# Opening of a four-layer fp32 transformer block: chunk 0's residual in PSUM, ids from SBUF, halved normalisation, new weave

### What is the reference?

```python
# L0: adapter (256 -> 64 -> 256) and layer norm, weights by language id
h = relu(x @ W1[lang] + b1[lang]);  y = x + h @ W2[lang] + b2[lang]
x = x + layernorm(y) * gamma[lang] + beta[lang]
# L1: gated FFN (256 -> 1024 -> 256), an expert by type id and a shared one, mixed by a gate
e = (gelu(x @ Wi0[typ]) * (x @ Wi1[typ])) @ Wo[typ]
s = (gelu(x @ sWi0) * (x @ sWi1)) @ sWo
w = softmax(relu(concat(e[:, 0], s[:, 0]) @ g0) @ g1);  x = x + w[0] * e + w[1] * s
# L2: x = x + x @ W[subj].T + b[subj]
# L3: FFN (256 -> 1024 -> 256), shared and per-subject output columns
h = gelu(x @ W1 + b1);  x = x + concat(h @ W2 + b2, h @ We[subj] + be[subj])
```

### Which lines change?

Chunk 0 no longer loads its token-major copy of x: TensorE multiplies the feature-major x by the identity and sums it with the adapted products in PSUM (`l0_first`). The ids are brought to SBUF by one DMA, from which SyncE reads all but the first. Statistics are taken from PSUM tile by tile; ScalarE's square root, the reciprocal and the normalisation go by halves of the chunk. GpSimd adds beta for chunk 0. The warm-up products become 4 of 256 columns (8 of 128 before), and some zero products (`keep_busy`) stand between the others. The first up step of layer 1 takes its lower products last. The second half of chunk 1's adapted products and the hidden products of chunk 2 move from ahead of layer 1 into its first two steps; the rest of the weave is laid anew.

```diff
         l0_h_ps = [ps[:, n, 0:TPB * P] for n in (0, 4, 4, 5)]
+        l0_first = [ps[:, n, 0:D] for n in (2, 3, 6, 7)]
...
-            load_l0(0)
-            load_x_tok(0)
+            load_l0(0, sp.value_load(ids[0:1, LANG:LANG + 1], min_val=0, max_val=l0_c.shape[0] - 1))
             load_x(1)
-            tid = [sp.value_load(typ[:, 0:1], min_val=0, max_val=l1_e.shape[0] - 1)]
-            for u in range(SLOTS):
-                if u == SLOTS // 2:
-                    load_x_tok(1)
-                    load_l0(1)
-                    load_x(2)
...
+            sp.wait_ge(ids_landed, 16)
+            tid = [read_id(TYP, l1_e.shape[0])]
+            load_first(0)
+            load_first(1)
+            load_x_tok(1)
+            load_first(2)
+            load_l0(1, read_id(LANG + 1, l0_c.shape[0]))
+            load_x(2)
+            load_first(3)
...
+            pool.wait_ge(l0_h, 1)
+            pool.wait_ge(first_x, 1)
+            for k in range(KB):
+                pool.tensor_scalar(xs[:, 0, k], xs[:, 0, k], l0c[:, 0, L0_BETA + k:L0_BETA + k + 1], None,
+                                   ALU.add).then_inc(first_beta, 1)
             lower_halves(Q_E0, el, eh)
...
+            def keep_busy(n, cols=P):
+                for _ in range(n):
+                    pe.matmul(ps[:, 5, 0:cols], warm[:], warm[:, 0:cols], start=True, stop=True)
+
+            def first_tokens(tiles):
+                for n in tiles:
+                    for k in range(KB):
+                        mm = pe.matmul(l0_first[n][:, k * P:(k + 1) * P], xs[:, 0, k, n * P:(n + 1) * P], ident[:],
+                                       start=False, stop=False)
+                    if n == NT - 1:
+                        mm.then_inc(first_x, 1)
+
+            def first_adapted():
+                pe.wait_ge(one_row, 1)
+                for n in range(NT):
+                    pe.wait_ge(l0_relu, n // TPB + 1)
+                    pe.matmul(l0_first[n], h0[:, 0, n * P:(n + 1) * P], l0c[0:A + 1, 0, L0_W2:L0_W2 + D],
+                              start=False, stop=True).then_inc(first_a, 1)
...
+                    if c == 0:
+                        keep_busy(1, A)
...
-            WOVEN = {3: (l0_adapted, 2), 6: (l0_turn, 1), 8: (l0_turn, 2),
-                     NF + 2: (l0_hidden, 3), NF + 3: (l0_adapted, 3), NF + 6: (l0_turn, 3)}
+            WOVEN = {0: [(l0_adapted, 1, range(TPB, NT))], 1: [(l0_hidden, 2)], 3: [(l0_adapted, 2)], NF - 1: [(l0_turn, 1)],
+                     NF + 2: [(l0_turn, 2)], NF + 4: [(l0_hidden, 3)], NF + 5: [(l0_adapted, 3)], S1 - 1: [(l0_turn, 3)]}
 
             pe.wait_ge(warm_ready, 1)
-            for n in range(2 * NT):
-                pe.matmul(ps[:, 7, 0:P], warm[:], warm[:], start=True, stop=True)
+            for n in range(NT):
+                pe.matmul(l0_first[n], warm[:], warm[:, 0:1].to_broadcast([P, D]), start=True, stop=False)
+            pe.wait_ge(ident_ready, 1)
+            pe.wait_ge(x_landed[0], 16)
+            first_tokens(range(TPB))
             l0_hidden(0)
-            l0_adapted(0)
+            first_tokens(range(TPB, NT))
+            first_adapted()
             l0_hidden(1)
-            l0_adapted(1)
+            keep_busy(2)
             l0_turn(0)
-            l0_hidden(2)
+            l0_adapted(1, range(TPB))
+            keep_busy(2)
...
+            act.dma_start(ids_s[:], ids[:]).then_inc(ids_landed, 16)
             act.dma_start(xs[:, 0], x[0]).then_inc(x_landed[0], 16)
...
             l0_relu_c(0)
-            l0_add_beta(0)
+            first_deviation(0)
+            first_deviation(1)
             upper_half(0)
+            l0_relu_c(1, [0])
             upper_half(1)
-            l0_relu_c(1)
-            l0_deviation(0)
-            l0_add_beta(1)
             for k in range(KB):
                 act.wait_ge(l0_x1, k + 1)
                 act.activation(x3h[:, k], xs[:, 0, k], ACT.Copy).then_inc(x1_hi, 1)
+            l0_relu_c(1, [1])
             upper_half(2)
-            l0_relu_c(2)
...
-            l0_residual(0)
-            l0_normalize(0)
+            for h in range(KB):
+                tiles = range(h * TPB, (h + 1) * TPB)
+                for n in tiles:
+                    dve.wait_ge(first_a, n + 1)
+                    dve.bn_stats(stats[:, 0, n], l0_first[n]).then_inc(l0_stats, 1)
+                l0_moments(0, tiles)
+            for h in range(KB):
+                at = slice(h * TPB, (h + 1) * TPB)
+                dve.wait_ge(l0_sd, h + 1)
+                dve.reciprocal(rs[:, 0, at], sd[:, 0, at]).then_inc(l0_rs, 1)
+                dve.wait_ge(l0_rs, h + 1)
+                for n in range(h * TPB, (h + 1) * TPB):
+                    dve.tensor_scalar(z[:, 0, n], l0_first[n], mv[:, 0, n, 0:1], rs[:, 0, n:n + 1],
+                                      ALU.subtract, ALU.mult).then_inc(l0_norm, 1)
             l0_finish(0)
```

More of the change, by code:

```diff
@@ L59 @@
 LN_EPS = 1e-5
+LANG, TYP, SUBJ = 0, NB, 2 * NB
 Q_E0, Q_S, Q_L2A = 0, NF, 2 * NF
@@ L90, in sequence, with build @@
     return b if isinstance(c, int) else b.with_bounds(min_val=0, max_val=NB - 1)
-def build(nc, x, x_tok, lang, typ, subj, l0_c, l1_e, l1_s, g0, g1,
+def build(nc, x, x_tok, ids, l0_c, l1_e, l1_s, g0, g1,
           l2_w, l2_b, l3_w, l3_we, l3_b1, l3_bo, out):
@@ L131, in build @@
         g_dif = sb("g_dif", [P, 2])
+        ids_s = sb("ids_s", [1, 3 * NB], mybir.dt.int32)
         with ExitStack() as early:
@@ L156, in build @@
         l0_h_ps = [ps[:, n, 0:TPB * P] for n in (0, 4, 4, 5)]
+        l0_first = [ps[:, n, 0:D] for n in (2, 3, 6, 7)]
         l0_a_ps = [ps[:, n:n + KB, :] for n in (2, 6, 6, 4)]
-        l0_t_ps = [ps[:, n:n + KB, :] for n in (0, 6, 6, 4)]
+        l0_t_ps = [ps[:, n:n + KB, :] for n in (0, 6, 4, 4)]
         x_landed = [sem(f"x_landed{c}") for c in range(NC)]
@@ L163, in build @@
         const_landed = sem("const_landed")
+        ids_landed = sem("ids_landed")
         raw_landed = [sem(f"raw_landed{u}") for u in range(SLOTS)]
@@ L170, in build @@
         l0_norm, l0_t, l0_x1 = (sem("l0_" + n) for n in ("norm", "t", "x1"))
+        first_a, first_x, first_beta = sem("first_a"), sem("first_x"), sem("first_beta")
         hi_act = sem("hi_act")
@@ L211, in load_l2, with load_l0, read_id, load_first @@
                              ).then_inc(raw_landed[q % SLOTS], 16)
-            def load_l0(b):
-                lid = sp.value_load(lang[:, b:b + 1], min_val=0, max_val=l0_c.shape[0] - 1)
+            def load_l0(b, lid):
                 sp.dma_start(l0c[:, b], l0_c[bass.ds(lid, 1)].rearrange("e p n -> (e p) n")).then_inc(l0_landed[b], 16)
+            def read_id(n, count):
+                return sp.value_load(ids_s[0:1, n:n + 1], min_val=0, max_val=count - 1)
+            def load_first(u):
+                sp.dma_start(raw[:, u], l1_e[bass.ds(tid[0], 1), u].rearrange("e p n -> (e p) n")).then_inc(raw_landed[u], 16)
             def load_x(c):
@@ L221, in load_x_tok @@
                 sp.dma_start(z[:, c], x_tok[c]).then_inc(xt_landed[c], 16)
-            load_l0(0)
-            load_x_tok(0)
+            load_l0(0, sp.value_load(ids[0:1, LANG:LANG + 1], min_val=0, max_val=l0_c.shape[0] - 1))
             load_x(1)
-            tid = [sp.value_load(typ[:, 0:1], min_val=0, max_val=l1_e.shape[0] - 1)]
-            for u in range(SLOTS):
-                if u == SLOTS // 2:
-                    load_x_tok(1)
-                    load_l0(1)
-                    load_x(2)
-                sp.dma_start(raw[:, u], l1_e[bass.ds(tid[0], 1), u].rearrange("e p n -> (e p) n")).then_inc(raw_landed[u], 16)
+            sp.wait_ge(ids_landed, 16)
[7 more added lines that the diff above has]
+            load_first(3)
             load_x_tok(2)
[L235 to L238, removed]
+            tid.append(read_id(TYP + 1, l1_e.shape[0]))
+            sid = [read_id(SUBJ + b, l2_w.shape[0]) for b in range(NB)]
             def expert(b):
@@ L246, in _ @@
             load_pieces(Q_E0, NF, expert(0), first=SLOTS)
+            load_x(3)
+            load_x_tok(3)
             sp.dma_start(g0s[:], g0[:]).then_inc(const_landed, 16)
@@ L354, in _, with product3 @@
         def _(pe):
-            def product3(to, wh, wl, xh, xl, start, stop, lower=None):
+            def product3(to, wh, wl, xh, xl, start, stop):
                 pe.matmul(to, wh, xh, start=start, stop=False)
                 pe.matmul(to, wl, xh, start=False, stop=False)
-                if lower is not None:
-                    pe.wait_ge(*lower)
                 return pe.matmul(to, wh, xl, start=False, stop=stop)
@@ L366, in l0_hidden @@
                 pe.wait_ge(l0_landed[b], 16)
+                if c == 2:
+                    pe.wait_ge(l0_relu, KB * 2)
                 if c == 3:
-                    pe.wait_ge(e_saved, 1)
+                    pe.wait_ge(l0_x1, KB * 3)
                 for k in range(KB):
@@ L373, in l0_hidden, with l0_adapted @@
                 mm.then_inc(l0_h, 1)
```

(125 more changed lines are left out.)

### Where does the old version spend its time?

One profiled execution on the slowest core, in us unless ns is written; L12 is line 12 of the kernel. 1 busy time (PEld: TensorE's weight loads), 2 busy tenths in 40 slices (PEclk: granted clock), 3 DMA queues, 4 the chain that ended last, 5 costly groups with the idle time before them and its releaser, 6 DMA issues.

```text
span 397.6 us, 5033 instructions
## 1 busy us (share of the span) xinstructions
PE 389.9 (98%) x1720; PEld 318.9 (80%) x1720; DVE 202.5 (51%) x321; ACT 175.2 (44%) x261; POOL 105.1 (26%) x76
## 2 busy tenths in 40 slices
PE   7999999999999999999999999999999999999996
PEld 5678878788888888888888888888888888888885
DVE  2455686276576576555533333476533233367522
ACT  3477564453326243544433232564433343465442
POOL 0338359405960499912000000500200000000000
PEclk9999999999999999999999999999999999999999
DMA  6866414000440032000100000000100000000101
GB/s 197 293 222 207 154 54 123 25 0 24 103 152 0 9 112 78 16 1 0 54 0 2 0 0 2 0 2 2 53 0 0 0 0 0 0 0 0 53 0 53
DMA packets 10594, 19.78 MB, mean 50 GB/s; under 512 B 3792, under 2 KB 5072, under 8 KB 10576
## 3 DMA queue, kind: packets, MB, share of 16 engines
q1 hardware_dynamic: 10432, 19.02, 14.8%
q10 hardware_dynamic: 144, 0.52, 0.4%
HBM read 17.45 MB, written 2.10 MB: 49 GB/s over the span
## 4 chain that ended last, share of the span: by engine, by line
PE 94%; DVE 2%; ACT 1%; DMA 1%; SPq 1%; issue 1%; DVEq 0%
PE ps L357 30%; PE ps L361 29%; PE ps L358 29%; PE ps L382 3%; PE ps L371 2%; PE ps L398 1%; DVE z L720 1%; DMA l0c<-l_c 1%; SPq L214 1%; DVE stats L710 0%; DVE hid L753 0%; ACT L593 0%; DVE z L707 0%; PE ps L498 0%; PE ps L505 0%
## 5 line engine op out<-in xcount | busy, mean ns | idle before, releaser
L753 DVE TENSOR_TENSOR hid<-ps,hid 128x512 f32<-128x512 f32 x64 | 44.1, 689 | 88.2 <-PE ps L361 81.0
L637 ACT ACTIVATE hh<-hid 128x512 fp32r<-128x512 f32 x64 | 40.4, 632 | 98.3 <-DVE hid L753 98.3
L758 DVE TENSOR_TENSOR hl<-hid,hh 128x512 fp32r<-128x512 f32 x64 | 59.2, 925 | 40.4 <-ACT hh L637 40.2
L633 ACT ACTIVATE hid<-ps 128x512 f32<-128x512 f32 x64 | 38.1, 596 | 54.6 <-PE ps L361 54.5
L850 DVE TENSOR_TENSOR hl<-hid,hh 128x512 fp32r<-128x512 f32 x32 | 23.3, 729 | 35.5 <-ACT hh L667 35.5
L357 PE MATMUL ps<-x1h,eh 128*128 128x512 f32 x96 | 37.6, 391 | 0.0
L361 PE MATMUL ps<-x1l,eh 128*128 128x512 f32 x96 | 37.4, 389 | 0.0
L357 PE MATMUL ps<-x1h,sh 128*128 128x512 f32 x96 | 37.3, 389 | 0.0
L358 PE MATMUL ps<-x1h,sl 128*128 128x512 f32 x96 | 37.3, 389 | 0.0
L361 PE MATMUL ps<-x1l,sh 128*128 128x512 f32 x96 | 37.3, 389 | 0.0
L358 PE MATMUL ps<-x1h,el 128*128 128x512 f32 x96 | 37.3, 389 | 0.0
(11 more groups left out here) (118 smaller groups left out, 760.4 us busy)
## 6 DMA issues: line engine op xcount, KB each, us to landing
raw<-l_e SPq DMA_DIRECT2D x16, 384.0 KB, 3.1
raw<-l_s SPq DMA_DIRECT2D x8, 384.0 KB, 3.2
z<-x_tok SPq DMA_DIRECT2D x4, 512.0 KB, 5.5
out<-xs SPq DMA_DIRECT2D x8, 256.0 KB, 2.1
raw<-l_w SPq DMA_DIRECT2D x8, 224.0 KB, 2.5
xs<-x SPq DMA_DIRECT2D x3, 512.0 KB, 5.0
xs<-x ACTq DMA_DIRECT2D x1, 512.0 KB, 3.2
g0s<-g SPq DMA_DIRECT2D x1, 512.0 KB, 3.7
```

What stands on the lines that cost most here:

```text
L633: act.activation(hid[:, s % 2], up[s % 2][:, 0], ACT.Gelu_apprx_tanh).then_inc(l1_gelu, 1)
L637: act.activation(hh[:, slot(i, s)], hid[:, s % 2], ACT.Copy).then_inc(l1_hi, 1)
L753: dve.tensor_tensor(hid[:, s % 2], up[s % 2][:, 1], hid[:, s % 2], ALU.mult).then_inc(l1_mul, 1)
L758: dve.tensor_tensor(hl[:, slot(i, s)], hid[:, s % 2], hh[:, slot(i, s)].bitcast(F32), ALU.subtract).then_inc(l1_split, 1)
```

### How long did it take before?

| | |
|---|---|
| median of 3 runs | 399.16 us (398.9 to 400.08) |
| profiled execution, its own time | 399.45 us |
| its span in the profile | 397.6 us |
| TensorE (PE) busy | 389.9 us, 98% |
| VectorE (DVE) busy | 202.5 us, 51% |
| ScalarE (ACT) busy | 175.2 us, 44% |
| GpSimd (POOL) busy | 105.1 us, 26% |
| TensorE's share of the chain that ended last | 94% |

### What was expected?

TensorE was taken to bound the kernel and its opening, where it runs at its lower clock level. The terms 7.5 + 1.0 + 0.8 - 1.9 - 1.2 gave 6.2 us gained, so 393.0 us, range 390.8 to 398.5.

### Faster or slower?

About level: a run takes 0.36% less time than it did.

| | before | after |
|---|---|---|
| median | 399.16 us (7 runs, 397.96 to 400.08) | 397.64 us (7 runs, 396.58 to 397.8) |
| ratio to the kernel before | | 0.9964, 95% interval 0.995 to 0.9977 |
| span of the profiled execution | 397.6 us | 394.8 us |
| its own time | 399.45 us | 396.58 us |
| first product of layer 1 starts | 22.15 us | 15.61 us |

The kernel became 0.36% faster, 1.5 us, where the new opening is 6.5 us shorter. The times of layer 1 and of two later landmarks in the last rows show where the gain stood and where it went: 6.5 us at the start of layer 1, 5.8 us at 60 us, 2.8 us at 112 us, and 2.8 us at the end of the span. The profiled execution of after is the quickest of its seven; the others take 0.8 to 1.2 us more, which the first experiment explains.

What follows compares the result with a forecast made beforehand.

Steps and rivals of the forecast that it cites:

- The clock: Opening: TensorE runs full-width products from about 1.1 us with almost no gap, so its clock rises near 7 us.
- The start of layer 1: End of the opening: layer 1 starts near 14.6 us, 7.5 us earlier than 22.15 us.
- its terms: From 5.9 us: 0.6 identity, 1.0 hidden, 1.0 ReLU, 1.7 adapted, 0.9 statistics/root, 1.6 normalising, 1.8 transposes, gamma, upper halves.
- Transposes, gamma and upper halves: Last piece of the opening ahead of layer 1, forecast at 1.8 us.
- Slow first products: Start of layer 1: its first products no longer run slow, 1.0 us saved.
- the wait in mid-layer: Middle of layer 1: the wait of 0.8 us on the normalised tile should go.
- the work moved: Chunk 2's hidden and half of chunk 1's adapted products, from ahead of layer 1 to later, cost about 1.9 us together.
- About 1.2 us of new short waits: Layer 1: it now chases its weights and activations, which costs about 1.2 us.

Runs made afterwards that it cites:

- the first experiment: The changed kernel again with no edit: 398.04 us, ratio 0.9962 (0.9946 to 0.9979).

### Why was the prediction wrong?

The forecast was 393.0 us, in a range of 390.8 to 398.5; 397.64 us was measured. The way was right and the gain was four times too large: 6.2 us forecast, 1.5 us measured.

**The clock: right in the traces of the change.** The forecast was that TensorE, which now runs from its warm-up to the adapted products without a pause, reaches its higher clock level near 7 us. It did at about 6.8 us: chunk 0's adapted products take 1.73 us instead of 3.75. The Trainium skill, "TensorE: Matmul & The Clock Gate", section "What's actually happening", puts it so: "the default state is throttled, and activity releases the throttle". The rows agree: the four identity products at 4.86 us took 1.85 us, the four at 7.85 us only 1.09.

**The start of layer 1: right in mechanism, 1.0 us too early.** 14.6 us was forecast (its terms add up to 14.5), 15.61 measured, against 22.15 before. The adapted products end at 10.67 us (10.2 forecast). From the second square root's end, at 11.68 us, to the last scaled tile VectorE takes 1.9 us instead of 1.6: two tiles read from PSUM take 1.0 us, where four read from SBUF took 1.38 before. Transposes, gamma and upper halves take 2.1 instead of 1.8.

**Slow first products, the wait in mid-layer and the work moved: right.** The forecast counted 1.0 us for first products of layer 1 that no longer run slow; they run at the higher level. It counted 0.8 us for a wait in mid-layer for chunk 1's scaled tile; 0.2 us of it are left. It took off 1.9 us for products moved behind the start of layer 1; in the chain these take 0.87 and 1.02 us.

**"About 1.2 us of new short waits": this step failed.** The forecast took off 1.2 us because layer 1 would now chase its weights and activations. That was a guess on layer 1's first steps, and from 15 to 45 us the trace of the change lists no wait of TensorE. What came instead is one wait at the far end of chunk 0's layer 1. The diff has its cause: chunk 3's transposes are put into the last step on TensorE (`S1 - 1: [(l0_turn, 3)]`), and its moments, root and scaling into the same step on VectorE and ScalarE. TensorE runs out of work at 87.4 us and begins chunk 1 at 91.1 us. Of these 3.7 us the transposes need 0.8 (as they take without a wait), so 2.9 us are lost; 2.43 of them are the wait for the first scaled tile, behind a table load of 1.28 us and a root of 0.30.

**And the pause lowered the clock, which the forecast had no term for.** In 11 of 14 executions of the changed kernel the granted clock is listed at 0.994 to 0.996; in the traced one of these it is at half from 90.6 to 94 us. They take 397.4 to 398.6 us; the three at 1.0 take 396.6 to 396.9. With the wait filled by products of zeros the kernel took 396.63 us, in all four executions to within 0.3 us, against 397.64 and 398.04 us in two measurements of the change: the clock's part is 1.0 to 1.4 us. The forecast had used the clock for the opening only, and had not asked where the new weave would make TensorE pause again.

**The main cause of the measured outcome, then:** the new opening gains 6.5 us at the start of layer 1, some 5.8 us at 60 us, and the transposes of chunk 3, woven one place too early on TensorE, give back 2.9 us by waiting and 1.0 to 1.4 us by the clock. With these transposes alone moved behind the next step's products the kernel took 393.64 us, 4.0 us less than the change and 1.4% under the kernel before. That is within 0.7 us of the forecast, but in part by luck: layer 1 starts 1.0 us later than forecast, and the 1.2 us of waits in its first steps did not come. With these two put right the sum would be 392.8 us; the 0.8 us from there to 393.64 was not traced to one place.

**How much of the gain is the clock alone?** This stays open in part. An early clock alone was not enough: the kernel before with 12 warm-up products instead of 8 also had its clock up by 6.5 us and took 399.07 us (399.22 for the kernel before beside it), since TensorE then waited 3.02 us for a ReLU, the clock fell, and a later wait for expert weights took 1.07 us; with ScalarE's order mended as well it took 398.39 us (398.95 beside it), since TensorE then waited 3.31 us for chunk 2's x and 0.80 us behind expert weights. The traces of the change have none of these waits; which of the shorter chain, the dropped transfer, the new order of the loads and the work moved behind the start of layer 1 removed them was not measured apart. The other way round, with the transposes moved and all identity products put behind the first hidden products, so that TensorE pauses again ahead of these, three executions took 395.9 to 397.3 us and three 393.9 to 394.2. In the traced one, of 396.0 us, the hidden products take 1.97 us, at the lower level, and layer 1 starts at 18.05 us, where it started at 15.39 without the pause. What the clock did in the quicker three is not known.

### What carries over to other kernels?

When a stage's work is woven into another, look on each engine at the step that produces and the step that consumes, and count the consumer's independent work between them: here 1.4 us of products stood against some 3.6 us (86.3 to 89.9 us) of gating, statistics, table load, root and scaling, and one call moved behind 18 more products repaired it. Price a pause of a busy TensorE twice, by its length (2.9 us here) and by the products that may run slow behind it (1.0 to 1.4 us). When the clock is to rise early, look for the pauses in which it would fall again: twice here another engine's order or a transfer held TensorE for over 3 us, and of the gain nothing clear of the noise was left in the one kernel and 0.6 us in the other.

### What did the runs show of the hardware?

The granted clock in the profile of the kernel before reads 1.00 throughout, its first 22 us too, where the adapted products took 3.75 us instead of 1.73: there the durations of like products told the level, and that column did not. A wait of 2.43 us with eight transposes behind it was followed by a fall of the clock to half in one trace and by none in another, at the same place of the same kernel; 11 of 14 executions list a clock of 0.994 to 0.996. With products of zeros in the wait the clock stayed at 0.999 to 1.0 in all four executions. GpSimd took 3.11 us to add beta to two tiles of 128x512 where ScalarE took 1.33 us; it was off the path here, as the sums were first used at 14.05 us and ready at 12.24.
